# A decoder layer: context chunks turned by VectorE from column quarters instead of by TensorE

### Which function is being tuned?

```python
x = x + attn(layernorm(x))                       # differential attention, 16 heads
x = x + xattn(layernorm(x), ctx_1024, ctx_1024)  # the part that the change touches
x = x + ffn(layernorm(x))                        # router, 16 experts, top 2, one shared expert

def xattn(q, k, v):                              # k = v = ctx_1024, 16 batches of 128 x 256, float32
    qp, kp, vp = q @ Wq.T + bq, k @ Wk.T + bk, v @ Wv.T + bv
    attn = softmax(qp / 8 @ kp.T)
    return gelu((attn @ vp) @ Wf.T + bf) + v     # v is also the residual
```

### What does the change do?

Each context chunk is fetched from memory once more, as four column quarters of 64 columns, each onto 32 partitions, four DMAs a chunk (tiles `cq`). VectorE turns each chunk by 32x32 blocks, one instruction a chunk, straight into `cT`. TensorE's transposes and ScalarE's copies go. The contraction index of `cT` now runs in pairs (2p, 2p+1) over the partitions, so the weights `A` and `M` are multiplied from columns taken with stride two. Of the key products three are divided over two half-steps. The first chunk's quarters are fetched in the third step (step 2, counted from 0), the others in steps 11, 16 and 18; the rows for the residual are loaded in steps 15, 19, 20 and 21 instead of 4, 10, 16, 20 and 21. One load of the head weights and two stores move by one or two steps.

```diff
-CTX_AT = {0: (12, 0), 1: (13, 0), 2: (20, 1), 3: (27, 1)}
+CTX_AT = {0: (11, 1), 1: (13, 0), 2: (20, 1), 3: (27, 1)}
...
-CTX_LOAD_AT = {0: 4, 1: 10, 2: 16, 3: 21}
-CTX1_AGAIN_AT = 20
+CTX_LOAD_AT = {0: 15, 1: 19, 2: 20, 3: 21}
+CTX_SPREAD_AT = {0: 2, 1: 11, 2: 16, 3: 18}
...
-WP_LOADED_AT = {7: (0, 4), 8: (4, 6), 9: (6, 7), 11: (7, 8)}
-STORED_AT = {3: (2, 0), 4: (2, 1), 5: (2, 2), 11: (3, 0), 12: (3, 1), 14: (3, 2)}
+WP_LOADED_AT = {7: (0, 4), 8: (4, 6), 9: (6, 8)}
+STORED_AT = {3: (2, 0), 4: (2, 1), 5: (2, 2), 12: (3, 0), 13: (3, 1), 14: (3, 2)}
...
-           "context": {0}, "u": {(0, 0), (0, 1)}, "out": {(0, 1)}}
+           "keys": {(0, 0), (0, 1), (1, 1)}, "u": {(0, 0), (0, 1)}, "out": {(0, 1)}}
...
-        Cx1 = at(201728, "Cx1", [P, CB, D])
+        cq = [at(o, f"cq{c}", [P, CB * CB, D // CB]) for c, o in enumerate((144384, 201728, 205824, 189440))]
...
-                        r = t.matmul(ps[:, A_IN, k * D:(k + 1) * D], Wraw[:, 1, e, k * P:(k + 1) * P], Wraw[:, 0, e, :],
+                        r = t.matmul(ps[:, A_IN, k * D:(k + 1) * D], Wraw[:, 1, e, k:D:KT], Wraw[:, 0, e, :],
...
-            def turn_context(c, bank, halves=(0, 1)):
-                t.wait_ge(ctx_in[c], 16)
...
-                        r = t.transpose(ps[:, bank + j // 2, lo:lo + P], context_of(c)[:, j, k * P:(k + 1) * P], ident[:, :])
...
+                if (c, e) in DIVIDED["keys"]:
+                    for half in halves:
+                        cols = slice(2 * half * P, 2 * (half + 1) * P)
+                        for k in range(KT):
+                            r = t.matmul(ps[:, bank, cols], A_T[:, k, e * P:(e + 1) * P], cT[c % 2][:, k, cols],
+                                         start=(k == 0), stop=(k == KT - 1))
...
+            def turn_context(c):
+                v.wait_ge(ctx_spread[c % 2], 16 * CB * (c // 2 + 1))
...
+                v.transpose(cT[c % 2][:, :, :].rearrange("p k (m t) -> p k m t", t=32),
+                            cq[c][:, :, :].rearrange("p m (i k) -> p k m i", k=KT)).then_inc(cT_put, 1)
...
-            def put_context(c, bank):
-                for i in range(2):
-                    a.wait_ge(ctx_turned, 2 * c + i + 1)
...
+            def spread_context(c):
+                for r in range(CB):
+                    q.dma_start(cq[c][32 * r:32 * (r + 1), :, :],
+                                ctx_1024[c * CB:(c + 1) * CB, :, 64 * r:64 * (r + 1)].rearrange(
+                                    "b (m t) c -> t (b m) c", t=32)).then_inc(ctx_spread[c % 2], 16)
```

More of the change, by code:

```diff
@@ L297, in decoder_layer @@
         ctx_in = [sem(f"ctx_in{c}") for c in range(NC)]
-        ctx1_in = sem("ctx1_in")
+        ctx_spread = [sem(f"ctx_spread{p}") for p in range(2)]
         Wqk_loaded, Wv_loaded = sem("Wqk_loaded"), sem("Wv_loaded")
@@ L321, in decoder_layer @@
             sem(n) for n in ("o_clipped", "o_squared", "o_summed", "bp_added", "o_normed", "o_made"))
-        ctx_turned, cT_put, keys_made, kT_put, vals_made, u_put = (
-            sem(n) for n in ("ctx_turned", "cT_put", "keys_made", "kT_put", "vals_made", "u_put"))
+        cT_put, keys_made, kT_put, vals_made, u_put = (
+            sem(n) for n in ("cT_put", "keys_made", "kT_put", "vals_made", "u_put"))
         x_added, ctx_added, s_made, nm_made, p_exped, p_turned, pT_put = (
@@ L383, in down_bank @@
             return 2 + j if c == NC - 1 else 2 + j % 2
-        def context_of(c):
-            return Cx1[:, :, :] if c == 1 else rows(Cx, c)
         def parts(place, here, divided):
@@ L565, in multiply_m @@
                 for e in range(KT):
-                    r = t.matmul(ps[:, M_IN, half * D:(half + 1) * D], Wraw[:, 2, e, half * P:(half + 1) * P], WfT[:, e, :],
+                    r = t.matmul(ps[:, M_IN, half * D:(half + 1) * D], Wraw[:, 2, e, half:D:KT], WfT[:, e, :],
                                  start=(e == 0), stop=(e == KT - 1))
@@ L569, in multiply_m, with project_keys @@
                     r.then_inc(m_made, 1)
-            def turn_context(c, bank, halves=(0, 1)):
-                t.wait_ge(ctx_in[c], 16)
-                if c == 0 and 0 in halves:
+            def project_keys(c, e, bank, halves=(0, 1)):
+                t.wait_ge(cT_put, c + 1)
+                if (c, e) == (0, 0):
+                    t.wait_ge(a_put, 1)
                     t.wait_ge(rests, 16)
-                if c == 0 and 1 in halves:
+                if (c, e) == (0, 1):
                     t.wait_ge(vt_put, 6)
-                if c == 1:
+                if (c, e) == (1, 0):
                     t.wait_ge(kT_put, 1)
-                if c == 2:
+                if (c, e) in ((1, 1), (2, 0)):
                     t.wait_ge(norm.put, 10)
[L581 to L585, removed]
-                        r = t.transpose(ps[:, bank + j // 2, lo:lo + P], context_of(c)[:, j, k * P:(k + 1) * P], ident[:, :])
[L587 to L597, removed]
                 if (c, e) == (2, 1):
@@ L601, in project_keys @@
                     t.wait_ge(norm.put, 12)
+                if (c, e) in DIVIDED["keys"]:
[4 more added lines that the diff above has]
+                                         start=(k == 0), stop=(k == KT - 1))
+                    if 1 in halves:
+                        r.then_inc(keys_made, 1)
+                    return
                 for k in range(KT):
@@ L607, in project_values @@
             def project_values(c, i, bank, halves=(0, 1)):
-                t.wait_ge(cT_put, 2 * (c + 1))
+                t.wait_ge(cT_put, c + 1)
                 if c == 0 and i == 0:
@@ L678, in between @@
                         multiply_m(half)
-                for c, place in CTX_AT.items():
-                    for halves in parts(place, (s, a), c in DIVIDED["context"]):
-                        turn_context(c, 6, halves)
                 for c, places in KEYS_AT.items():
                     for e in range(KT):
-                        if (s, a) == places[e]:
-                            project_keys(c, e, KEYS_IN[c][e])
+                        for halves in parts(places[e], (s, a), (c, e) in DIVIDED["keys"]):
+                            project_keys(c, e, KEYS_IN[c][e], halves)
                 for c, places in U_AT.items():
@@ L699, in between @@
                         if c == 1:
-                            t.wait_ge(cT_put, 8)
+                            t.wait_ge(u_put, 4)
                         turn(norm, NC + c, 6, xn)
@@ L1117, in between @@
                     subtract_first(3, REST_AT.index((s, a)))
+                for c, place in CTX_AT.items():
+                    if (s, a) == place:
+                        turn_context(c)
                 if (s, a) == (STEPS - 1, 1):
@@ L1168, in turn_x3 @@
                             xq[c - 1][:, :, :].rearrange("p m (i k) -> p k m i", k=KT)).then_inc(x3_put, 1)
+            def turn_context(c):
+                v.wait_ge(ctx_spread[c % 2], 16 * CB * (c // 2 + 1))
+                if c == 0:
+                    v.wait_ge(v_made, 6)
+                if c == 1:
+                    v.wait_ge(qk_made, 4 * NC)
+                if c >= 2:
+                    v.wait_ge(vals_made, 2 * (c - 1))
+                v.transpose(cT[c % 2][:, :, :].rearrange("p k (m t) -> p k m t", t=32),
+                            cq[c][:, :, :].rearrange("p m (i k) -> p k m i", k=KT)).then_inc(cT_put, 1)
             def put_logits(n, chunks):
@@ L1515, in put_weights @@
                 a.activation(tile[:, :, :], ps[:, bank, :].rearrange("p (k e) -> p k e", k=KT), ACT.Copy).then_inc(put, 1)
-            def put_context(c, bank):
-                for i in range(2):
-                    a.wait_ge(ctx_turned, 2 * c + i + 1)
-                    a.activation(cT[c % 2][:, :, 2 * i * P:2 * (i + 1) * P].rearrange("p k (j t) -> p k j t", j=2),
-                                 ps[:, bank + i, :].rearrange("p (j k t) -> p k j t", j=2, k=KT), ACT.Copy).then_inc(cT_put, 1)
             def put_keys(c, e, bank):
@@ L1558, in between @@
                     put_weights(M_T, M_IN, m_made, m_put_)
-                for c, place in CTX_AT.items():
-                    if (s, a_) == place:
-                        put_context(c, 6)
                 for c, places in KEYS_AT.items():
@@ L1793, in add_context @@
                     g.wait_ge(norm.normed, CB * NC + b + CB)
-                if b == CB:
-                    g.wait_ge(ctx1_in, 16)
+                    g.wait_ge(ctx_in[b // CB], 16)
                 g.tensor_tensor(X[:, b, :], X[:, b, :], Cx[:, b, :], ALU.add).then_inc(ctx_added, 1)
@@ L1955, in fetch_context @@
             def fetch_context(c):
-                q.dma_start(context_of(c), rows(cv, c)).then_inc(ctx_in[c], 16)
+                q.dma_start(rows(Cx, c), rows(cv, c)).then_inc(ctx_in[c], 16)
+            def spread_context(c):
[3 more added lines that the diff above has]
+                                    "b (m t) c -> t (b m) c", t=32)).then_inc(ctx_spread[c % 2], 16)
             def spread_x3(c):
```

(13 more changed lines are left out.)

### Where does the old version spend its time?

The page is one execution under the profiler, slowest core; times in us unless marked ns, Lnnn a source line. Parts: engine busy times, 40 slices in busy tenths (PEclk is TensorE's granted clock), DMA queues, the critical chain, the costliest instruction groups (busy, mean ns, idle before and its releaser), DMA issues.

```text
span 528.2 us, 10605 instructions
## 1 busy us (share of the span) xinstructions
PE 510.7 (97%) x3706; PEld 355.8 (67%) x3706; DVE 329.2 (62%) x717; ACT 241.8 (46%) x376; POOL 219.9 (42%) x430
## 2 busy tenths in 40 slices
PE   8988899999999999999999999999999999999998
PEld 7554455546555656665674475467999999999457
DVE  6978877899998996996534752212344444443285
ACT  8346665665665666643504100102555555554110
POOL 2545787577554754504020056850233333333200
PEclk9999998999999999999999999999999999999999
DMA  7984373454551409992199326235343434341472
GB/s 240 250 239 153 102 225 108 148 174 134 144 142 38 163 4 102 254 237 80 42 325 349 122 60 242 98 98 64 73 111 90 110 91 110 91 101 51 157 281 80
DMA packets 92612, 75.05 MB, mean 142 GB/s; under 512 B 49968, under 2 KB 85936, under 8 KB 90768
## 3 DMA queue, kind: packets, MB, share of 16 engines
q1 hardware_dynamic: 88576, 63.19, 45.5%
q0 software_dynamic: 3792, 10.39, 5.4%
q10 hardware_dynamic: 192, 0.79, 0.7%
HBM read 46.87 MB, written 27.08 MB: 140 GB/s over the span
## 4 chain that ended last, share of the span: by engine, by line
PE 72%; DVE 13%; issue 5%; DMA 3%; ACT 3%; SPq 2%; POOL 1%; DVEq 0%; POOLq 0%; ACTq 0%
PE ps L748 17%; PE ps L809 16%; PE ps L761 10%; PE ps L820 8%; PE ps L523 3%; DVE nmax L1003 3%; PE ps L511 2%; PE ps L454 2%; PE ps L650 2%; PE ps L625 2%; PE ps L490 2%; DVE OT L1010 2%; DMA pack_q<-qk_parts 1%; PE ps L827 1%; PE ps L603 1%
## 5 line engine op out<-in xcount | busy, mean ns | idle before, releaser
L809 PEld LDWEIGHTS ps<-xt,Wn 128*128 128x128 f32 x752 | 91.1, 192 | 3.0 <-issue 0.7
L809 PE MATMUL ps<-xt,Wn 128*128 128x128 f32 x752 | 91.5, 275 | 0.1
L1003 DVE TENSOR_REDUCE nmax<-ps 128x8 f32<-128x1024 f32 x64 | 77.5, 1215 | 17.7 <-PE ps L490 16.8
L1787 POOL DMA_INDIRECT y_rows<-yo,goes_to x47 | 45.2, 962 | 85.9 <-DVE yo L1287 85.6
L1507 ACT ACTIVATE prob<-ps 128x1024 f32<-128x1024 f32 x64 | 65.4, 1021 | 26.6 <-PE ps L511 26.5
L1279 DVE TENSOR_TENSOR ht<-sa,ps 128x256 f32<-128x256 f32 x47 | 19.7, 420 | 72.6 <-PE ps L820 70.1
L1604 ACT ACTIVATE sil<-ps 128x512 f32<-128x512 f32 x32 | 19.1, 597 | 95.4 <-PE ps L748 95.3
L1617 ACT ACTIVATE Wn<-W 128x1024 f32 x47 | 49.6, 1057 | 28.2 <-PE ps L761 15.9
L748 PE MATMUL ps<-xT,W2s 128*128 128x512 f32 x128 | 60.4, 594 | 0.2 <-DVE hTs L1202 0.2
L748 PE MATMUL ps<-xT,W1s 128*128 128x512 f32 x124 | 58.8, 596 | 0.7 <-ACT sil L1604 0.6
L761 PE MATMUL ps<-W3s,hTs 128*128 128x256 f32 x256 | 55.9, 379 | 0.0
(11 more groups left out here) (193 smaller groups left out, 790.0 us busy)
## 6 DMA issues: line engine op xcount, KB each, us to landing
W<-in_L_ffn_routed_w_dram SPq DMA_DIRECT2D x16, 512.0 KB, 8.9
pack_q<-qk_parts SPq DMA_DIRECT2D x48, 128.0 KB, 3.1
xg<-x_slots SPq DMA_DIRECT2D x92, 64.0 KB, 2.4
x_slots<-zero SPq DMA_DIRECT2D x11, 512.0 KB, 11.7
qk_parts<-part SPq DMA_DIRECT2D x21, 256.0 KB, 3.0
pack_k<-qk_parts SPq DMA_DIRECT2D x42, 128.0 KB, 3.1
W<-in_L_ffn_routed_w_dram SPq DMA_DIRECT2D x4, 1024.0 KB, 9.0
yg<-y_rows SPq DMA_DIRECT2D x4, 1024.0 KB, 8.7
```

Of the source, the lines that this page charges most:

```text
L809: r = t.matmul(ps[:, 2 + p, h * P:(h + 1) * P], Wn[:, n % 3, k, h * P:(h + 1) * P], xt[:, p, k, :], start=(k == 0), stop=(k == KT - 1))
L1003: v.tensor_reduce(nmax[:, s % 4, a, :, :], ps[:, b:b + 2, :].rearrange("p m (h t) -> p m h t", h=4), AX_X, ALU.max, negate=True).then_inc( ...
L1787: g.indirect_dma_start(out=y_rows, out_offset=bass.IndirectOffsetOnAxis(ap=goes_to[:, n:n + 1].bitcast(U32), axis=0), in_=yo[:, p, :], in_ ...
```

### What were the times without the change?

| | |
|---|---|
| median of 3 runs | 528.34 us |
| profiled execution | 529.43 us, span 528.2 us |
| TensorE matmul busy | 510.7 us (97%) |
| VectorE busy | 329.2 us (62%) |
| ScalarE busy | 241.8 us (46%) |
| GpSimd busy | 219.9 us (42%) |
| chain that ended last | PE 72%, DVE 13%, issue 5%, DMA 3%, ACT 3%, SyncE's queue 2% |

### What happened to the run time?

New time over old: 1.0099, so slower.

The median is 533.59 us against 528.57 us before, 18 runs each; the ratio is 1.0099 (95% interval 1.0081 to 1.0118), some 5.2 us more. It leaves out the longest run after, 539.74 us, which was in a slower state, over 1.5% above the shortest. The profiled execution took 536.07 us, 2.5 us over the median, so the trace shows one of the longer ones.

A forecast was written before the change was run, and what follows sets the result against it. It took VectorE to set the attention steps' pace up to about 130 us, then TensorE with VectorE close behind. Terms of +0.7, -1.2, +0.4, +0.3 and -0.4 made about -0.2 us: 528.1 us, range 524.0 to 532.0.

The forecast's parts named there:

- The price of one turn: Block turn of one context chunk on VectorE: 1.25 us each, 5.0 us for all four.
- The first two chunks: Steps around their turns: 2.5 us of VectorE work meets idle time of 0.8 and 0.2 us, so +0.7 us.
- The third chunk: Steps around its turn: TensorE loses about 1.4 us on the path, VectorE regains most of its lag, -1.2 us.
- The fourth chunk: Steps around its turn: VectorE's turn stands ahead of the normalization TensorE's next turn needs, +0.4 us.
- SyncE's order: SyncE's load queue: moved context load frees up to 0.7 us of TensorE, four quarter loads enter third step; +0.3 us.
- The halved key products: Key products divided over half-steps: they even out TensorE's work, -0.4 us.
- The warning: Slower, near 533 us, if VectorE's turns count in full (+5) and TensorE gives nothing back; slower by over 1%: 0.07.

### Why was the prediction wrong?

The forecast was 528.1 us, no change, with 532.0 as its upper end; the kernel took 533.59 us. The main cause is the work moved to VectorE. With its four turns left out, and ScalarE copying the quarters unturned in their place, the kernel took 530.74 us, 1.0022 times the kernel before instead of 1.0099: the turns account for some 4.0 of 5.2 us (by the two intervals, an estimate of 2.5 to 5.6 us). The load order is the second cause: with the first chunk's quarters left out 2.0 us came back. The two come to more than 5.2 us, which the intervals allow; neither is known closely.

The forecast failed where it let TensorE's relief and VectorE's idle time pay for the turns. All four turns lie on the chain that ended last, with 3.80 us of their 4.9; kernel after (start, length, what):

```profile
103.08 0.69 DVE cT L1168
...
111.60 1.18 DVE cT L1168
...
152.08 1.24 DVE cT L1168
...
189.63 0.69 DVE cT L1168
```

Of TensorE's 32 transposes before, only the third chunk's eight were on that chain, with 0.88 us:

```profile
145.36 0.88 PE ps L586 x8
146.24 0.33 PE ps L511 x8
...
147.58 1.91 PE ps L603 x4
```

**The price of one turn was right.** Forecast at 1.25 us, measured at 1.233. The Trainium skill ("VectorE: DVE Perf Modes", The three transpose paths) lists VectorE's block transpose at 311 ns and TensorE's at 390 ns for 128x128 in bf16. The trace, for eight float32 blocks, has 1.233 us on VectorE and, for the third and the fourth chunk, 1.04 us on TensorE. The page's figures have VectorE's as the cheaper, the trace TensorE's, and the trace decides here; but more hung on whose path the time lay.

**The first two chunks were mis-sized.** The step counted +0.7 us, with VectorE's idle time taking up part of the turns. The stretch from step 11 to step 16 lost 3.93 us in the profiled execution. A kernel with the same instructions there, its first loads moved earlier, whose clock stayed at 1.00, lost 1.28 us; with the second chunk alone given back to TensorE and ScalarE it was 0.55 us. So VectorE's turn of the second chunk cost about 0.7 us by itself, and 2.65 us were the clock's. Steps 13 and 14 say the same: 12.00 us with the turn, 11.27 with that chunk given back, 11.26 with all turns left out. Without that turn the two steps still took 1.0 us more than the 10.24 us of before, and steps 11 and 12, ahead of them, 0.47 us less with the change; no run isolates these two.

**The clock was left out of the sum.** In the profiled execution TensorE, waiting for VectorE's maxima, had 1.25 and 1.21 us of work in two successive 2 us windows, and its granted clock then was 0.50, the lower of its two levels, for 6 us. The profile before already had such a fall: 0.69 in the 5 us from 85 us on, behind a wait for a DMA. The Trainium skill ("TensorE: Matmul & The Clock Gate", What's actually happening) says that the engine's recent activity decides whether its clock is halved. The trace agrees in both places: TensorE had idled before each fall. What the falls add shows in the clock recorded for every execution. After the change only two of 18 kept a mean clock of 1.000, at 531.31 and 531.82 us; of 23 executions of the kernel before eleven did, with a median of 528.31 us. So the change costs some 3.3 us where the clock holds; the rest of the 5.2 us goes with falls, which came more often after it. With VectorE's turns left out, five executions of twelve kept 1.000, with a median of 529.37 us (527.66 to 531.06): some 2.2 of the 3.3 us are the turns'. The turns are not the only way to a fall, as in the profiled execution without them the clock fell at 123 us too. Eight unread transposes as filler on TensorE, with VectorE's turns kept, gave 533.55 us, ratio 1.0067 (1.0033 to 1.0100), not clear of the change; with the clock at 1.00 step 11 to step 16 still took 1.12 us more than before.

**The third chunk failed as a step.** It counted -1.2 us: TensorE released by 1.4, VectorE catching up later. Without VectorE's turn the two steps around it took 9.87 us instead of 10.69, so TensorE's relief is real, but 0.82 us. With the turn they took 10.98 us, and the steps up to 27 did not win that back: from 16:0 to 27:0 the change lost 0.39 us. The chain shows why; kernel after, 150 to 156 us (start, length, what):

```profile
150.98 1.11 issue
152.08 1.24 DVE cT L1168
153.32 0.12 DVE newton L1065
...
153.46 0.24 DVE newton L1066
...
153.72 0.23 DVE yo__56 L1067
...
154.01 1.11 issue
155.12 0.72 DVE OT L997
155.84 0.02 issue
155.86 0.25 DVE rden L1001
```

Before, the chain of the same steps was TensorE's work nearly throughout (its lines from 145.36 us stand above). Now it runs on VectorE, one operation behind the other; the two "issue" pieces are VectorE's row maxima, which the timeline has running there (1.22 us from 150.94 and from 153.98). VectorE had 0.34 us of slack in 5 us and was given 1.23; the lead passed to it.

**The fourth chunk was right in kind.** Forecast +0.4 us, since the turn stands ahead of a normalization that TensorE needs; the two steps around it took 13.48 us against 12.77, +0.71, and 12.78 without the turn. TensorE had been taken to set the pace there; the chain before runs on VectorE from 182.4 us on.

**SyncE's order was mis-sized.** It counted +0.3 us: a context load gone from step 4, four loads put into the third step. The steps up to 11 lost 1.73 us. With the four loads issued ahead of the first step instead, they took 0.55 us less than before the change, with one clock fall of a like length in each of the traces: 0.55 us is near the up to 0.7 counted for the missing context load, and at their place in the third step the four loads cost 2.28 us, where the balance had left them about 1.0. With these loads left out (VectorE turning rows of x instead) the kernel took 532.12 us, ratio 1.0061. TensorE's longest wait for packed keys was 2.1 us with the loads and 0.4 us without, 0.8 before. So the 2.18 us of issue were not absorbed: SyncE was issuing for 26.2 of the 28.2 us from there on, and the delay reached the key pieces 22 us later.

**The halved key products were not isolated.** Forecast -0.4 us; step 12 took 5.86 us against 6.30, but it also lost the first chunk's transposes, and without VectorE's turns it took 4.99 us. No run leaves the halving out alone.

**The warning named the outcome, in part by luck.** It had the time near 533 us if VectorE's turns count in full and nothing comes back from TensorE. Most of the turns' time did count, 3.80 of 4.9 us on the chain, but TensorE gave back 0.82 us at the third chunk, and the loads and the clock made up for it. It was priced as the unlikely case although the stretches read showed VectorE busy 93 to 97% of three of the four places.

Left open: giving back the second chunk and moving the first loads together left the kernel at 532.56 us (ratio 1.0058), no better than either alone, although in its profiled execution the steps from 0:1 to 16:0 took 1.6 us less than before, with no clock fall in them. The start of that execution, ahead of the moved loads, was 3.6 us longer, with the clock at 0.50 from 36 to 42 us. No run isolates that.

### What carries over to other kernels?

Before work is moved from a 97% busy engine to one with a lower total, the busy share in the very stretch that receives it says more than the total: here VectorE was 62% busy over the span and over 90% in three of the four stretches that got the turns, and all four turns came to lie on the chain. An engine that stops being the limit also idles, and for TensorE that can cost more than the wait, since its clock may fall: here 2.65 us for the fall, beside 1.28 us lost without one. Loads added to a full in-order queue are paid by what stands behind them: here 2.18 us of issue made key pieces late 22 us on.

### What was not expected of the hardware?

TensorE's clock halved without a long pause: work of 1.25 and 1.21 us in two 2 us windows came before 6 us at 0.50, at a cost of 2.65 us. It is not certain either: in another profiled execution of the same instructions TensorE had 0.78 and 1.45 us of work in two successive windows and kept its clock. The times after the change range from 531.3 to 539.7 us, against 527.3 to 532.5 before, and go with the mean clock recorded for each: nine executions at 0.997 took 531.66 to 533.79 us, three at 0.990 534.60 to 538.38 us, and the one at 0.981 took 539.74 us. What makes the clock fall in one execution and not in another is open.
